# Relative attention on eight cores: the shifted reads are asked for by GpSimd instead of SyncE

## The chip, the cores and the metric

The kernel runs on the 8 cores of one Trainium2 chip. Each core owns one batch element of the result, and computes some layers for all eight. A time is in microseconds (us) of the device, for the slowest core, from the start to the end of one execution. PE is TensorE, ACT is ScalarE, DVE is VectorE, POOL is GpSimd, SP is SyncE; PEld is the loading of PE's weights.

## What is computed

The model is a chain of eight layers, each followed by a residual sum and a layer norm. The change lies in the first, an attention with relative positions, of 8 batch elements, 16 heads of 8 features and 512 positions:

```python
content_score = jnp.einsum('bhsp,bhtp->bhst', q + u, k)
pos_score = jnp.einsum('bhsp,htp->bhst', q + v, pos)
pos_score = _relative_shift(pos_score)
score = (content_score + pos_score) / jnp.sqrt(jnp.float32(P))
weights = jax.nn.softmax(score, axis=-1)
out = jnp.einsum('bhst,bhtp->bhsp', weights, val)
```

`_relative_shift` pads every row of `pos_score` by one column, lays the rows out one after the other and reads them again with another row length: row s is moved by an amount that depends on s.

## The kernel before

`relative_attention` (L762) handles 128 heads (8 batch elements by 16) one after the other; head g has TB = 4 tiles of 128 query rows and 512 keys. Every engine has its program written out by hand as a loop over steps i from -6 to 130, and works at several heads in one step:

- PE, in step i, makes the content scores of head i+1 and i+2 (`content`, L975, into a ring of three PSUM banks), the position scores of head i+5 (`position`, L964, into `p_ps`) and turns the weights of heads i-1 and i (`turn`, L983).
- ACT, in step i and tile by tile, takes the exponentials of head i+1 (L1073) and copies the position scores of head i+5 from PSUM to `pc` (`keep`, L1080). In the steps whose number leaves 3 when divided by 4 it also makes three tensors `full` for a later group of heads, with an Identity (L1047): `qu`, `qv` and the keys. `full` has two buffers, so the third waits for POOL to be done with the first (L1046).
- DVE adds content score and shifted position score of head i+1 and keeps the row maximum (`score`, L1109), and copies the turned weights out of PSUM (L1116). `score` of a head needs the data of the shifted read in `rel`.
- POOL, in step i, masks the keys of head i+3 (`mask`, L901, L906; three buffers `own_k`), and in the steps that leave 3 it splits the three `full` tensors into halves of 16 bits (`split`, L882, with the two instructions L890 and L899).
- SP makes the shift through memory. `write` (L923) takes the copies of head g in `pc` to one of AHEAD = 5 scratch arrays in HBM, in four transfers by 32 partitions (L929); `read` (L931) brings the array back as 1 MB with a row step that is one element shorter (L935), into one of RINGS = 3 buffers `rel`. A read needs all four writes of its head landed (`out_done`), and the scores of head g-3, which used the same buffer (`s_ready`). A write needs the scratch array's last read landed (`rel_ready`), which is five heads back.

Each engine takes its instructions strictly in this order. SP's is: the four writes of head g, then the read of head g - SP_AHEAD, with SP_AHEAD = 1:

```python
for g in range(HEADS + SP_AHEAD):
    if g < HEADS:
        write(g)
    if g >= SP_AHEAD:
        read(g - SP_AHEAD)
```

The order of POOL's step is: the mask, then the splits that `attention_schedule` (L734) puts into it. Semaphores count: `pc_ready` the copies, `c_ready` the content scores, `split_ready` the splits, `own_k_ready` the masks. Everything after this layer (from L2264) is untouched.

Of the kernel before, what the change touches and what calls it, by code (L numbers as in the profile page):

```python
# [20 lines left out]
TB = S // P  # L21
# [673 lines left out]
HEADS = B * H  # L695


AHEAD = 5
RINGS = 3
KEPT = 3  # L700
WIN = S + P
SP_AHEAD = 1
QUAD = 32
PARTS = P // QUAD
EXS = 3
# [56 lines left out]
def relative_attention(nc, m, tag, a, scratch, shared_consts):  # L762
# [5 lines left out]
    with nc.cleanup_on_exit():  # L768
# [12 lines left out]
        with nc.cleanup_on_exit():  # L781
# [8 lines left out]
            with nc.Block() as block:  # L790
                @block.sync
                def _(sp):
                    for dst, src in consts:
                        sp.dma_start(dst[:], a[src]).then_inc(loaded, 16)
                    for dst, src in late[:3]:
                        sp.dma_start(dst[:], a[src]).then_inc(rest_loaded, 16)
# [47 lines left out]
        rel = [sb(f"rel{u}", [P, TB, S]) for u in range(RINGS)]  # L844
# [16 lines left out]
        out_done = [sem(f"out_done{u}") for u in range(AHEAD)]  # L861
        rel_ready = [sem(f"rel_ready{u}") for u in range(RINGS)]
        rows = [scratch[u].rearrange("(t p c) -> p t c", p=P, c=WIN) for u in range(AHEAD)]
        slanted = [bass.AP(scratch[u].tensor, P - 1, [[WIN - 1, P], [P * WIN, TB], [1, S]]) for u in range(AHEAD)]
# [6 lines left out]
        with nc.Block() as block:  # L871
            @block.gpsimd
            def _(pool):

                for u in range(KEPT):
                    nc.gpsimd.memset(pc[u][:, :, WIN - 1:WIN], 0.0).then_inc(zeroed, 1)
                for j in range(GROUPS):
                    nc.gpsimd.memset(qv[j][:, S:S + 2], 0.0).then_inc(zeroed, 1)
                for u in range(2):
                    nc.gpsimd.memset(vals[u][:], 1.0).then_inc(zeroed, 1)  # L880

                def split(operand):  # L882

                    kind, b, j = operand
                    n = operand_at[operand]
                    dst, mark = {"qu": (qu, lo_of_q), "qv": (qv, lo_of_q), "k": (kk, lo_of_k)}[kind]
                    pool.wait_ge(full_ready, n + 1)
                    if n >= 2:
                        pool.wait_ge(split_ready, n - 1)
                    nc.gpsimd.tensor_scalar(high[n % 2][:], full[n % 2][:], mark, None, ALU.mult).then_inc(high_ready, 1)  # L890
                    pool.wait_ge(high_ready, n + 1)
                    if b >= 1:

                        g = (b - 1) * H + MEMBERS * (j + 1)
                        if kind == "k":
                            pool.wait_ge(own_k_ready, g)
                        else:
                            pool.wait_ge(c_ready if kind == "qu" else p_ready, TB * g)
                    nc.gpsimd.tensor_tensor(dst[j][:, 0:S], full[n % 2][:], high[n % 2][:], ALU.add).then_inc(split_ready, 1)  # L899

                def mask(g):  # L901
                    b, j, c = head_of(g)
                    pool.wait_ge(split_ready, operand_at["k", b, j] + 1)
                    if g >= OWNS:
                        pool.wait_ge(c_ready, TB * (g - OWNS + 1))
                    nc.gpsimd.tensor_scalar(own_k[g % OWNS][:], kk[j][:], marks[:, 2 + c:3 + c], None, ALU.mult).then_inc(own_k_ready, 1)  # L906

                for i in range(first, last + 1):
                    if i >= 0 and i + OWNS < HEADS:
                        mask(i + OWNS)  # L910
                    for job in steps.get(i, ()):
                        if job[0] == "q":
                            split(("qu", *job[1:]))
                            split(("qv", *job[1:]))
                        elif job[0] == "k":
                            split(job)
                    if i == first:
                        for g in range(OWNS):
                            mask(g)

            @block.sync
            def _(sp):
                def write(g):  # L923
                    sp.wait_ge(pc_ready, TB * (g + 1))
                    if g >= AHEAD:
                        sp.wait_ge(rel_ready[(g - AHEAD) % RINGS], 16 * ((g - AHEAD) // RINGS + 1))
                    for n in range(PARTS):
                        part, cols = slice(n * QUAD, (n + 1) * QUAD), slice(P - (n + 1) * QUAD, P - n * QUAD + S)
                        sp.dma_start(rows[g % AHEAD][part, :, cols], pc[g % KEPT][part, :, cols]).then_inc(out_done[g % AHEAD], 16)  # L929

                def read(g):  # L931
                    sp.wait_ge(out_done[g % AHEAD], PARTS * 16 * (g // AHEAD + 1))
                    if g >= RINGS:
                        sp.wait_ge(s_ready, TB * (g - RINGS + 1))
                    sp.dma_start(rel[g % RINGS][:], slanted[g % AHEAD]).then_inc(rel_ready[g % RINGS], 16)  # L935

                sp.wait_ge(zeroed, KEPT + GROUPS + 2)
                for g in range(HEADS + SP_AHEAD):
                    if g < HEADS:
                        write(g)  # L940
                    if g >= SP_AHEAD:
                        read(g - SP_AHEAD)
                for u in range(RINGS):
                    sp.wait_ge(rel_ready[u], 16 * ((HEADS - u + RINGS - 1) // RINGS))

# [1468 lines left out]
```

## Time and profile before

| | us |
|---|---|
| median of three runs (lowest, highest) | 2697.67 (2694.72, 2743.48) |
| the profiled execution | 2690.92 |
| its span on the slowest core, core 7 | 2689.1 |
| spans of the eight cores | 2653.5 to 2689.1 |
| busy on core 7: PE, DVE, ACT, POOL | 2169.0, 1900.3, 1747.9, 1296.3 |
| relative attention on core 7: first and last score | 62.8 and 967.3 |

The span runs from the first to the last instruction of a core; the rows below are of core 7. An engine's busy time is the sum over the program, and stages differ in what holds them: the share of DMA, for one, is over nine tenths in the first third of the span and about two tenths behind it. Issuing a DMA does not count as busy time of the engine that issues it. The rows of SP are issues, with the time that issuing took, not the time of the transfer; the time to landing is told apart. Idle time of an engine is named after the semaphore that came last by the profile, and a wait for several can be put down to the wrong one.

### The profile page before, as it was taken

How to read it: one execution, taken by the hardware profiler on the slowest of the kernel's cores; microseconds unless marked ns; L12 is line 12 of the kernel's file. 1: busy time of each engine (PE TensorE's matmuls, PEld its weight loads, DVE VectorE, ACT ScalarE, POOL GpSimd, SP SyncE). 2: the span in 40 equal slices, each digit the busy share in tenths (PEclk: the TensorE clock that was granted, in tenths of full speed). 3: DMA queues.
4: the chain of work that ended last, by engine and by line, in shares of the span. 5: the costliest groups of instructions: out<-in, count | busy, mean ns of one | idle time of the engine just before them, and what ended most of it. 6: DMA issues, size and time to landing. Idle time of an engine off the chain costs nothing. (4 is left out here: it accounts for less than half of the span.)

```text
span 2689.1 us, 49998 instructions; the slowest of 8 cores (2653.5 to 2689.1 us)
## 1 busy us (share of the span) xinstructions
PE 2169.0 (81%) x17330; PEld 1273.6 (47%) x17330; DVE 1900.3 (71%) x3191; ACT 1747.9 (65%) x3536; POOL 1296.3 (48%) x849
## 2 busy tenths in 40 slices
PE   3888888988988978677777776997888988898856
PEld 1444444444444434444444443665555646464533
DVE  2677777777777855899999998226675758576642
ACT  3888877887888856567676765325665657465612
POOL 4645544544545205688888887103241524233220
PEclk7999999999999999899999999778999999899966
DMA  4999999999999920202020100402222222223200
GB/s 133 320 313 303 308 282 299 314 291 303 302 307 323 312 86 8 41 6 37 2 41 2 25 2 9 123 1 61 64 74 67 69 74 60 76 50 89 58 1 4
DMA packets 196998, 352.29 MB, mean 131 GB/s; under 512 B 25446, under 2 KB 43756, under 8 KB 194988
## 3 DMA queue, kind: packets, MB, share of 16 engines
q1 hardware_dynamic: 195308, 346.40, 43.4%
q8 instruction: 140, 2.29, 0.4%
q10 hardware_dynamic: 1440, 2.70, 0.3%
q14 instruction: 110, 0.90, 0.1%
HBM read 161.84 MB, written 142.87 MB: 113 GB/s over the span
## 5 line engine op out<-in xcount | busy, mean ns | idle before, releaser
L666 POOL TENSOR_TENSOR l1a_prob<-l1a_ex,l1a_rec 128x1024 f32<-128x1024 f32 x256 | 514.9, 2012 | 84.0 <-ACT l1a_rec L623 84.0
L1109 DVE CUSTOM_DVE_ANT_0 l0a_s<-l0a_ring_psum,l0a_rel 128x512 f32<-128x512 f32 x512 | 350.9, 686 | 236.4 <-PE l0a_ring_psum L981 162.3
L1080 ACT ACTIVATE l0a_pc<-l0a_pps_psum 128x640 f32<-128x640 f32 x512 | 356.4, 697 | 90.3 <-PE l0a_pps_psum L972 87.6
L1073 ACT ACTIVATE l0a_ex<-l0a_s,l0a_ntop 128x512 f32<-128x512 f32 x512 | 368.6, 720 | 64.0 <-DVE l0a_ntop L1109 56.5
L988 PE MATMUL l0a_ring_psum<-model_ident,l0a_ex 128*128 128x128 f32 x2048 | 321.8, 281 | 73.3 <-DVE l0a_ntop L1109 70.6
L615 ACT ACTIVATE l1a_ex<-l1a_s_psum 128x1024 f32<-128x1024 f32 x256 | 262.7, 1027 | 177.8 <-PE l1a_s_psum L530 177.3
L1116 DVE COPY l0a_et<-l0a_ring_psum 128x512 f32<-128x512 f32 x512 | 351.6, 688 | 7.6 <-PE l0a_ring_psum L988 5.5
L580 DVE TENSOR_REDUCE l1a_top<-l1a_s_psum 128x128 bf16<-128x1024 f32 x256 | 311.0, 1215 | 8.1 <-PE l1a_s_psum L523 8.1
L587 DVE TENSOR_REDUCE l1a_total<-l1a_ex 128x128 f32<-128x1024 f32 x256 | 309.5, 1209 | 2.5 <-ACT l1a_ex L615 2.4
L906 POOL TENSOR_SCALAR l0a_own_k<-l0a_kk,l0a_marks 128x512 f16<-128x512 f16 x128 | 199.4, 1564 | 227.5 <-PE l0a_ring_psum L981 227.4
L988 PEld LDWEIGHTS l0a_ring_psum<-model_ident,l0a_ex 128*128 128x128 f32 x2048 | 234.2, 143 | 155.3 <-DVE l0a_ntop L1109 97.8
L530 PE MATMUL l1a_s_psum<-l1a_top,l1a_minus 128*128 128x512 bf16 x512 | 156.6, 388 | 160.7 <-DVE l1a_top L580 160.6
L890 POOL TENSOR_SCALAR l0a_high<-l0a_x,l0a_marks 128x512 f16<-128x512 f32 x96 | 150.1, 1563 | 221.6 <-ACT l0a_x L1047 221.6
L1976 ACT ACTIVATE l2fa_ex<-l2fa_s_psum,l2fa_ntop,l2fa_scq 128x128 f32<-128x128 f32 x384 | 171.6, 458 | 122.0 <-DVE l2fa_ntop L2066 121.9
L981 PE MATMUL l0a_ring_psum<-l0a_own_k,l0a_qu 128*128 128x512 f16 x512 | 200.6, 392 | 7.7 <-DVE l0a_ntop L1109 7.7
L523 PEld LDWEIGHTS l1a_s_psum<-l1a_own_q,l1a_kk 128*128 128x128 f16 x2048 | 137.5, 99 | 69.0 <-issue 8.8
L971 PE MATMUL l0a_pps_psum<-l0a_pos,l0a_qv 128*128 128x128 f16 (+3 forms) x512 | 156.3, 306 | 16.9 <-ACT l0a_pc L1080 13.5
L545 PE MATMUL l1a_o_psum<-l1a_prob,l1a_own_v 128*32 128x128 f32 x4096 | 166.2, 280 | 3.8 <-POOL l1a_prob L666 3.8
L2012 POOL TENSOR_TENSOR l2fa_ksum<-l2fa_cos_partk,l2fa_sin_partk 128x512 f32<-128x512 f32 x48 | 65.0, 1354 | 206.8 <-DVE l2fa_sin_partk L2041 129.3
L523 PE MATMUL l1a_s_psum<-l1a_own_q,l1a_kk 128*128 128x128 f16 x2048 | 158.0, 221 | 7.7 <-DMA l1a_own_q<-l1a_q_lo 7.5
L972 PE MATMUL l0a_pps_psum<-l0a_pos,l0a_qv 128*128 128x512 f16 (+3 forms) x512 | 156.6, 306 | 0.0
L2022 POOL TENSOR_TENSOR l2f_kt<-l2fa_ksum,l2fa_rn 64x512 f32<-64x512 f32 x96 | 124.3, 1295 | 50.4 <-issue 18.8
(340 smaller groups left out, 4170.9 us busy)
## 6 DMA issues: line engine op xcount, KB each, us to landing
scratch<-l0a_pc SPq DMA_DIRECT2D x512, 272.0 KB, 6.1
l0a_rel<-scratch SPq DMA_DIRECT2D x128, 1024.0 KB, 9.5
l2fa_swappedk<-l2fa_rawk SPq DMA_DIRECT2D x192, 64.0 KB, 2.0
l2fa_swappedq<-l2fa_rawq SPq DMA_DIRECT2D x192, 64.0 KB, 2.0
l2f_wqkv<-in_L_ffn_Wqkv SPq DMA_DIRECT2D x6, 1536.0 KB, 7.7
l2f_vev<-l2fa_v SPq DMA_DIRECT2D x48, 128.0 KB, 2.3
l1fw_w<-in_L_ffn_w SPq DMA_DIRECT2D x16, 256.0 KB, 6.0
l2f_wo<-in_L_ffn_Wo SPq DMA_DIRECT2D x6, 512.0 KB, 9.0
```

What stands on the lines that cost most here:

```text
L523: last = nc.tensor.matmul(s_ps[n % SLOTS][:, b, :], kk[g % 2][:, ts(b * TB + k, P)], own_q[c][:, ts(b * TB + q, P)], start=(b % HALF == 0) ...
L580: nc.vector.tensor_reduce(top[n % SLOTS][:], s_ps[n % SLOTS][:].rearrange("p b q -> p q b"), AX.X, ALU.max).then_inc(top_ready, 1)
L587: nc.vector.tensor_reduce(total[n % EXS][:], ex[n % EXS][:], AX.X, ALU.add).then_inc(total_ready, 1)
L615: nc.scalar.activation(ex[n % EXS][:], s_ps[n % SLOTS][:].rearrange("p b q -> p q b"), ACT.Exp, scale=inv_scale).then_inc(ex_ready, 1)
L666: nc.gpsimd.tensor_tensor(prob[n % PROBS][:].rearrange("p b q -> p q b"), ex[n % EXS][:], rec[n % EXS][:].rearrange("p (q b) -> p q b", b= ...
L906: nc.gpsimd.tensor_scalar(own_k[g % OWNS][:], kk[j][:], marks[:, 2 + c:3 + c], None, ALU.mult).then_inc(own_k_ready, 1)
L981: nc.tensor.matmul(ring[content_place(TB * g + t) % RING][:], qu[j][:, ts(t, P)], own_k[g % OWNS][:], start=True, stop=True).then_inc(c_re ...
L988: done = nc.tensor.transpose(ring[turn_place(TB * g + k) % RING][:, ts(t, P)], ex[g % EXS][t][:, ts(k, P)], m.ident[:])
L1073: nc.scalar.activation(ex[g % EXS][t][:], s[t][:], ACT.Exp, scale=-1.0, bias=ntop[:, g % 2, t:t + 1]).then_inc(ex_ready, 1)
L1080: nc.scalar.activation(pc[g % KEPT][:, t, :], p_ps[t % 2][:, first_col:first_col + WIN], ACT.Copy).then_inc(pc_ready, 1)
L1109: nc.vector.tensor_tensor_reduce(s[t][:], ring[content_place(TB * g + t) % RING][:], rel[g % RINGS][:, t, :], 1.0, 3.0e38, ALU.add, ALU.mi ...
L1116: nc.vector.tensor_copy(et[g % MEMBERS][k][:], ring[turn_place(TB * g + k) % RING][:]).then_inc(et_ready, 1)
```

## The change

`read` moves from SP's program into POOL's, word for word but for the engine. In step i POOL now does the mask of head i+3, then the read of head i+3 (READ_AHEAD = 3), then the splits of the step; READ_AHEAD takes the place of SP_AHEAD. SP's loop has only the writes left, and SP still waits at its end for the last reads. The waits of the read are the same two, and the first three reads stand in the steps -3, -2 and -1. Buffers, transfers and all other programs stay as they are.

```diff
-SP_AHEAD = 1
+READ_AHEAD = 3
...
+                def read(g):
+                    pool.wait_ge(out_done[g % AHEAD], PARTS * 16 * (g // AHEAD + 1))
+                    if g >= RINGS:
+                        pool.wait_ge(s_ready, TB * (g - RINGS + 1))
+                    pool.dma_start(rel[g % RINGS][:], slanted[g % AHEAD]).then_inc(rel_ready[g % RINGS], 16)
+
                 for i in range(first, last + 1):
                     if i >= 0 and i + OWNS < HEADS:
                         mask(i + OWNS)
+                    if 0 <= i + READ_AHEAD < HEADS:
+                        read(i + READ_AHEAD)
                     for job in steps.get(i, ()):
...
-                def read(g):
-                    sp.wait_ge(out_done[g % AHEAD], PARTS * 16 * (g // AHEAD + 1))
-                    if g >= RINGS:
-                        sp.wait_ge(s_ready, TB * (g - RINGS + 1))
-                    sp.dma_start(rel[g % RINGS][:], slanted[g % AHEAD]).then_inc(rel_ready[g % RINGS], 16)
-
                 sp.wait_ge(zeroed, KEPT + GROUPS + 2)
-                for g in range(HEADS + SP_AHEAD):
-                    if g < HEADS:
-                        write(g)
-                    if g >= SP_AHEAD:
-                        read(g - SP_AHEAD)
+                for g in range(HEADS):
+                    write(g)
```

## Rows read from the trace of the kernel before

**Rows 1.** Busy time by stretch: us, busy (count) per engine, PEclk, DMA share, GB/s.

```profile
0.00:970.00 970.00, 814.48 (x4882) 427.99 (x4882) 694.35 (x1627) 753.75 (x1214) 461.02 (x333) 0.97 0.93 290
```

**Rows 2.** Busy time in two stretches inside relative attention; columns as above.

```profile
70.00:170.00 100.00, 85.34 (x523) 45.53 (x522) 75.45 (x178) 84.42 (x137) 58.83 (x42) 0.98 0.99 312
...
470.00:570.00 100.00, 91.14 (x560) 47.81 (x558) 75.58 (x174) 83.23 (x136) 54.90 (x39) 0.98 0.96 305
```

**Rows 3.** Line L1109: its instructions; what ended the idle time before them.

```profile
L1109 DVE CUSTOM_DVE_ANT_0 l0a_s<-l0a_ring_psum,l0a_rel x512: 677/685/693, 62.8 to 967.3; 128x512 f32<-128x512 f32 x171
...
  PE l0a_ring_psum L981: 162.3, 190
  issue: 36.8, 15
  DMA l0a_rel<-scratch: 36.1, 14
```

**Rows 4.** Timeline of SyncE, 488 to 512 us: start us, us, instruction.

```profile
488.66 1.06 SPq L935 DMA_DIRECT2D l0a_rel<-scratch  x1
491.60 3.23 SPq L929 DMA_DIRECT2D scratch<-l0a_pc  x4
495.24 1.22 SPq L935 DMA_DIRECT2D l0a_rel<-scratch  x1
498.83 3.58 SPq L929 DMA_DIRECT2D scratch<-l0a_pc  x4
502.51 1.04 SPq L935 DMA_DIRECT2D l0a_rel<-scratch  x1
...
509.83 0.89 SPq L935 DMA_DIRECT2D l0a_rel<-scratch  x1
```

**Rows 5.** Line L935: landing of the reads issued at 488.66 and at 502.51.

```profile
DMA to landing us min/median/max: 9.3/9.3/9.3
...
DMA to landing us min/median/max: 8.4/8.4/8.4
```

**Rows 6.** Timeline of DVE, first scores of heads 60, 61 and 63.

```profile
491.51 0.69 DVE L1109 CUSTOM_DVE_ANT_0 l0a_s<-l0a_ring_psum,l0a_rel 128x512 f32<-128x512 f32 x1 [1.12 <-PE l0a_ring_psum L981]
...
498.03 0.69 DVE L1109 CUSTOM_DVE_ANT_0 l0a_s<-l0a_ring_psum,l0a_rel 128x512 f32<-128x512 f32 x1 [1.39 <-PE l0a_ring_psum L981]
...
511.04 0.69 DVE L1109 CUSTOM_DVE_ANT_0 l0a_s<-l0a_ring_psum,l0a_rel 128x512 f32<-128x512 f32 x1 [0.18 <-PE l0a_ring_psum L981]
```

**Rows 7.** Waits of SyncE: line, releaser, us in total, times, longest.

```profile
SPq L929 <- ACT l0a_pc L1080: 310.6, 125, 5.5
...
SPq L935 <- DMA scratch<-l0a_pc: 54.1, 41, 4.8
```

**Rows 8.** Line L935, all reads: ns min/median/max of issuing; time to landing.

```profile
L935 SPq DMA_DIRECT2D l0a_rel<-scratch x128: 376/991/1862, 52.4 to 952.4; - x128
...
DMA to landing us min/median/max: 6.3/9.5/12.0
```

**Rows 9.** Timeline of POOL, 477 to 512 us.

```profile
487.99 1.56 POOL L906 TENSOR_SCALAR l0a_own_k<-l0a_kk,l0a_marks 128x512 f16<-128x512 f16 x1 [3.93 <-PE l0a_ring_psum L981]
495.68 1.56 POOL L890 TENSOR_SCALAR l0a_high<-l0a_x,l0a_marks 128x512 f16<-128x512 f32 x1 [6.13 <-ACT l0a_x L1047]
497.33 1.16 POOL L899 TENSOR_TENSOR l0a_qu<-l0a_x,l0a_high 128x512 f16<-128x512 f32 x1
...
504.03 3.11 POOL L906 TENSOR_SCALAR l0a_own_k<-l0a_kk,l0a_marks 128x512 f16<-128x512 f16 x2
```

**Rows 10.** Timeline of ACT, 493 to 512 us.

```profile
498.12 0.69 ACT L1080 ACTIVATE l0a_pc<-l0a_pps_psum 128x640 f32<-128x640 f32 x1
498.70 0.69 ACT L1047 ACTIVATE l0a_x<-l0a_om_psum,l0a_cols 128x512 f32<-128x512 f32 x1
```

**Rows 11.** Line L899: the splits of `qu` from 60 to 970 us.

```profile
L899 POOL TENSOR_TENSOR l0a_qu<-l0a_x,l0a_high x30: 1151/1159/1164, 59.2 to 866.4; 128x512 f16<-128x512 f32 x30
```

**Rows 12.** DMA issues of the page: KB each, median us to landing.

```profile
scratch<-l0a_pc SPq DMA_DIRECT2D x512, 272.0 KB, 6.1
```

## The prediction

> **What bounds the kernel now.** I began with the stretches of the program, to find the stage of the change. Relative attention fills the first 970 us of 2689, and there DMA is busy 93% of the time at 290 GB/s [rows 1]. Of the profiled execution 2689.1 us lie between its first and last instruction and 1.8 us around them (2690.92); the median of the runs is 2697.67, so I make the sum against 2690.92 and add 6.75 to compare it with the runs.
>
> Next, two stretches inside the stage [rows 2]. DMA is busy 96 to 99% at 305 to 312 GB/s, PE 85 to 91%, ACT 83 to 84%, DVE 75%, POOL 55 to 59%. DMA is the fullest resource, and what remains to be gained by feeding it better is 1 to 4% of 900 us; I take 3%, 27 us.
>
> Then the list of what DVE waited for at L1109, the sum of content and position score [rows 3]: 162.3 us are put down to PE, 36.8 to "issue", 36.1 to the read `l0a_rel`. The name of the releaser misleads. The read of head 61 starts at 488.66 [rows 4] and lands 9.3 us later [rows 5], at 497.96; the first score of head 61 starts at 498.03 after 1.39 us of idle time put down to PE [rows 6]. So here the score starts 0.07 us after its data. Head 63: read at 502.51, landed 8.4 us later at 510.9, score at 511.04 [rows 4, 5, 6]. Reads set the pace at such heads; the reader should see that a read lands just in time, and that one which comes later stops DVE.
>
> Why no earlier? SyncE issues, in order, the four writes of head g+1 and then the read of head g. It waits 310.6 us for the copies of ACT (125 times) and 54.1 us, in 41 of the reads, for a write to land [rows 7]. Its issuing is not full; its order and the landing are what hold a read.
>
> **The change part by part.** *SyncE loses 128 reads.* Each took 0.99 us of issuing in the median, 0.38 to 1.86 [rows 8]. SyncE idles 310.6 us for ACT anyway [rows 7], and a write starts as soon as its copies are done, so this gives nothing by itself. The 54.1 us of waiting move along with the reads to POOL.
>
> *POOL gains 128 waits and 128 issues.* Its trace has no DMA, so the price x of one read on POOL is unknown. The nearest rows are SyncE's issues of the same transfer: 0.38, 0.99 and 1.86 us [rows 8]. I take 1.0, the median of the same read, and keep both ends. That load fits: 128 x 1.0 us over the stage adds about 14 us to the 55 busy us of 100, and 1.86 us would add 26 [rows 2].
>
> The Trainium skill ("DMA: Bandwidth & Descriptors", Specifications) gives about 1 us to the first byte for a DMA from GpSimd and about 0.6 us for one from SyncE, a rule against this change. No row here shows a DMA from GpSimd; by that rule alone an estimate of 0.4 us more on each of 30 late reads would be 12 us, and the sum below would come to about 2720.
>
> *Order on POOL, three heads of four.* POOL does mask(i+3), read(i+3), then the operand splits of step i. The read needs the landing of its writes and the scores of head g-3. For head 62 the mask starts at 487.99 and ends at 489.55 [rows 9], long before SyncE's read at 495.24. SyncE's fourth write of head 63 ended at 491.60 + 3.23 = 494.83 [rows 4], so it then waited 0.41 us: the writes of head 62 landed at about 495.2. POOL can't read earlier either, and no time is won. Behind the waiting read stand the splits.
>
> *The splits wait behind the read.* POOL's first split of that step started at 495.68 [rows 9]. With the read before it, it starts at 495.24 + x when that is later: a delay d = x - 0.44, so 0.56 us for x = 1.0, nothing for 0.38, 1.42 for 1.86. Who waits for it? `full` has two buffers, so ACT's third Identity (L1047, the keys) needs the split of `qu` done. That ended at 497.33 + 1.16 = 498.49, and ACT started the keys at 498.70 [rows 9, 10], directly behind its copy at 498.12. The cover is 0.2 us at most. I charge d in full, since ACT works in order: 0.56 us in each of the 30 steps with splits (30 splits of `qu` in the trace [rows 11]), 17 us.
>
> *The read behind the splits is late.* In the next step mask(63) can't start before the last split, at 504.03, and ends at 505.59 [rows 9]. SyncE had read head 63 at 502.51, so POOL's read comes 3.08 + d later: at 506.15 for x = 1.0. It lands between 6.3 us (the fastest read of the trace) and 8.4 us (this head's own) later [rows 5, 8], at 512.45 to 514.55, against a score at 511.04: 1.4 to 3.5 us late, 2.45 in the middle. For x = 0.38 this is 0.85 to 2.95, for 1.86 (d, and an issue 0.87 us longer than the one within those landings) 3.1 to 5.2. The row that this part is nearest to is the middle: the writes of head 64, issued from 498.83 [rows 4], are then mostly out of the way, which speaks for the fast end, while DMA is 96% busy, which speaks for the slow one.
>
> *What goes against it.* If DVE stops at head 63, heads 60 and 61 of the next four find their data landed: their waits of 1.12 and 1.39 us, and 0.18 at head 63 itself, fall away [rows 6], 2.7 us in four heads. The reads after head 63 are a little earlier: mask(64) ends at 504.03 + 3.11 + 0.56 + 1.0 = 508.7 against SyncE's read at 509.83. I count nothing for that, as DMA is full.
>
> **Sum.** Per four heads 2.45 - 2.7 = -0.25 us, times 30 is -8; ACT's delay +17; together +9 on 2690.92, 2700 for a profiled execution, and about **2707** as a median of the runs. In x, one microsecond more costs two at the late read and one at the split: the sum is 30 x (0.31 + 3 (x - 1)). For x = 0.38 it would be -46, which the full DMA cuts to -27; for 1.86 it is +87.
>
> **Rivals.** *POOL's issue is dear.* One mechanism: POOL's time for a read stands twice ahead of the late read and once ahead of ACT's keys. From x = 1.5 us the sum passes +54 us, 2%; at 1.86 it is 2690.92 + 87 + 6.75 = 2785. For it: POOL would issue 512 rows of 2 KB that SyncE needed up to 1.86 us for [rows 8]. Against it: half of SyncE's issues took 0.99 or less.
>
> *Two queues help the reads.* In SyncE's queue a read stands behind four writes of 272 KB [rows 12] issued in the 3.2 us before. Where it goes past them, its landing falls from 9.5 us towards 6.3 [rows 8], which covers the 3.08 us of lateness, and the waits of 2.7 us in four heads go as well. The floor is the full DMA: -27 us, 2671; with transfers that also run better together -50, 2648, a gain just under 2%. Against it: the order in which full DMA engines serve adds no capacity, and the read needs writes that this order makes later. The Trainium skill ("DMA: Bandwidth & Descriptors", Queues, rings and completion order) states that each DMA engine goes round-robin over the queues with work, packet by packet, which is this case; the trace before has all of these transfers in one queue and can't show it.
>
> *The transfers are hidden anyway.* If DMA alone sets the stage, reads issued a few microseconds later change nothing: 2698. For it: 96 to 99% busy [rows 2]. Against it: the scores that start 0.1 us behind a landing.
>
> **How the numbers follow.** The forecast with its near surroundings (x from 0.8 to 1.4, 2690 to 2745) has 0.45, the hidden transfers 0.13, dear issuing 0.30, two queues that help 0.12. A measurement of this kernel can tell about 2% from no change, 54 us. Faster by more takes the better end of the second rival and beyond: 0.04. Slower by more is dear issuing and a little of the forecast's upper edge: 0.32. Within 2%: 0.64. The range runs from 2671, the full-DMA floor, to 2785, the dear end: 0.06 below, 0.13 above. The forecast's own range is 2690 to 2745.
>
> **What would show it.** Right: SyncE's rows have writes alone; POOL's mask behind the last split is followed at once by a read, some 3 to 4 us later against the write of the next head than SyncE's; the first scores of every fourth head (59, 63, 67) wait 1.4 to 3.5 us, those of the others hardly; ACT's keys at the Identity line start 0.5 us later against their copy, behind `qu`. A POOL issue of 1.5 us or more, with POOL over 75 busy us of 100, shows the first rival; a median landing under 7.5 us with DVE's waits at the scores well under 235 us the second; a changed order with DMA at 97% and the same 905 us the third. The prediction would be wrong if POOL's issue costs several microseconds, or if DMA serves two queues better or worse than one.

## The result, and the profile after

The changed kernel is slower: 2743.14 us median (2739.81 to 2795.67), the kernel before 2696.19 us in the same job, ratio 1.0212 [1.0173, 1.0251]. Executions in which one die ran at a lower clock are left out of all ratios below, and where most executions of a kernel were of that kind its profiled time stands in place of a median. The profiled execution took 2745.97 us; its slowest core is core 1, span 2744.2 us.

Busy time by stretch (us, busy (count) of PE, PEld, DVE, ACT, POOL, PEclk, DMA share, GB/s), of the kernel after; these answer to [rows 1, 2]:

```profile
0.00:1020.00 1020.00, 819.16 (x4825) 445.19 (x4829) 685.84 (x1600) 750.51 (x1203) 560.94 (x461) 0.93 0.86 275
70.00:170.00 100.00, 79.05 (x456) 44.48 (x455) 65.78 (x153) 76.35 (x123) 62.60 (x50) 0.91 0.87 273
470.00:570.00 100.00, 84.64 (x524) 45.59 (x521) 70.83 (x163) 77.79 (x125) 63.04 (x51) 0.93 0.88 285
100.00:900.00 800.00, 672.74 (x4071) 370.85 (x4069) 569.16 (x1305) 624.10 (x1003) 461.97 (x371) 0.95 0.88 285
```

DMA is no longer full: 0.87 and 0.88 where it was 0.99 and 0.96 [rows 2]. No engine took its place; all but POOL are less busy per 100 us, and POOL's rows here count its issues of reads as busy time (102.4 us over the program), unlike SyncE's. In the last row's stretch the kernel before has 0.97 at 304 GB/s. Per unit of busy share DMA moves no less (285/0.88 = 324 GB/s against 304/0.97 = 313); it stands idle more.

The scores, line L1108 after (L1109 before); this answers to [rows 3]:

```profile
L1108 DVE CUSTOM_DVE_ANT_0 l0a_s<-l0a_ring_psum,l0a_rel x512: 679/684/693, 65.6 to 1029.4; 128x512 f32<-128x512 f32 x171
...
  PE l0a_ring_psum L980: 144.9, 165
  issue: 112.3, 29
  DMA l0a_rel<-scratch: 29.3, 4
```

The last score starts at 1029.4 for 967.3, 62 us later; behind it the program takes 2744.2 - 1029.4 = 1714.8 us, for 1721.8 before. The whole loss lies in relative attention. "issue" grew from 36.8 to 112.3 us. Such a wait is again one for a read: the first score of head 59 starts at 516.70 after 3.85 us put down to "issue", and its read landed at 516.58.

GpSimd's reads, line L912 after: ns min/median/max of issuing, what ended POOL's idle time ahead of them, time to landing. It answers to [rows 8]:

```profile
L912 POOL DMA_DIRECT2D l0a_rel<-scratch x128: 797/797/957, 55.6 to 1017.3; - x128
...
  DMA scratch<-l0a_pc: 181.5, 48
  PE l0a_ring_psum L980: 69.3, 8
...
DMA to landing us min/median/max: 5.7/9.2/12.5
```

The queues of the page after (packets, MB, share of 16 engines) and its issues (KB each, median us to landing), for [rows 12]:

```profile
q1 hardware_dynamic: 127724, 212.17, 25.4%
q0 software_dynamic: 34816, 134.23, 16.3%
...
scratch<-l0a_pc SPq DMA_DIRECT2D x512, 272.0 KB, 6.8
l0a_rel<-scratch POOLq DMA_DIRECT2D x128, 1024.0 KB, 9.2
```

So x, GpSimd's time for a read, is 0.80 us. A read lands no later than before (9.2 for 9.5); the writes do, 6.8 us for 6.1.

POOL's timeline after, around the splits of one step (start us, us, instruction, [idle <-releaser]); it answers to [rows 9]:

```profile
494.87 0.80 POOL L912 DMA_DIRECT2D l0a_rel<-scratch  x1 [0.76 <-DMA scratch<-l0a_pc]
497.70 1.55 POOL L890 TENSOR_SCALAR l0a_high<-l0a_x,l0a_marks 128x512 f16<-128x512 f32 x1 [2.02 <-ACT l0a_x L1046]
...
506.04 1.56 POOL L906 TENSOR_SCALAR l0a_own_k<-l0a_kk,l0a_marks 128x512 f16<-128x512 f16 x1
507.55 0.80 POOL L912 DMA_DIRECT2D l0a_rel<-scratch  x1
508.40 1.57 POOL L906 TENSOR_SCALAR l0a_own_k<-l0a_kk,l0a_marks 128x512 f16<-128x512 f16 x1
509.92 0.80 POOL L912 DMA_DIRECT2D l0a_rel<-scratch  x1
...
522.09 0.80 POOL L912 DMA_DIRECT2D l0a_rel<-scratch  x1 [9.47 <-PE l0a_ring_psum L980]
```

The reads are those of heads 58, 59, 60 and 61. Head 59's stands behind the splits and the mask, 1.7 us after its writes landed (505.87); head 60's follows 2.4 us later, then none for 12 us. The writes of head 61 were issued from 508.00, just behind the read of head 59, and landed at 521.79, after 13.8 us; its read goes 0.3 us later (the idle time named after PE ends with that landing). Before, the writes of head 61 took 8.2 us.

**The stage as a loop.** From the traces I worked out, for heads 16 to 115 and as a mean over all eight cores of each profiled execution, five times that follow each other: from ACT's last copy of head g to the landing of its writes, from there to the issue of the read, to its landing, to the first score, and to the last copy of head g+4. Together they are four steps, so a microsecond more in the loop is a quarter of one in a head's step.

```
us               copies to   to read   to its    to first  to copies  step
                 writes land  issued   landing    score    of g+4     (sum/4)
before              9.20       1.47      9.38      0.77      7.66      7.12
after              10.21       1.12      9.19      1.88      7.69      7.52
```

The other view is DVE's idle time ahead of the first score of a head, by the head's place in a group of four (head 60 is a first, head 63 a fourth):

```
us per head      first   second   third   fourth    sum
before            1.79     1.37    0.71     0.69    4.57
after             0.81     2.17    0.64     2.44    6.05
```

1.48 us more in each of 32 groups is 47 us, as much as the difference of the medians. Over the eight cores of the two profiled executions the spans differ by 61 us in the mean, so this view does not hold all of it. The fourth head is late, as forecast. The second is too: its 0.80 us more take back most of the 0.98 us that the first gained. From the first issue of a head's writes to the last landing it took 8.6, 8.6, 9.8 and 9.7 us in the four places before; now it takes 8.1, 12.0, 9.1 and 11.6.

### The profile page after: what moved, and what is told of

It is laid out like the page before. It is cut to its first block and busy times, and to the rows that moved or that the text cites. A ratio compares the mean times of both kernels' runs of the same rounds, so it can differ in the third digit from the quotient of the medians.

```text
span 2744.2 us, 49998 instructions; the slowest of 8 cores (2713.2 to 2744.2 us)
## 1 busy us (share of the span) xinstructions
PE 2169.3 (79%) x17330; PEld 1284.8 (47%) x17330; DVE 1907.5 (70%) x3191; ACT 1747.3 (64%) x3536; POOL 1396.8 (51%) x977
## 3 DMA queue, kind: packets, MB, share of 16 engines
q1 hardware_dynamic: 127724, 212.17, 25.4%
q0 software_dynamic: 34816, 134.23, 16.3%
## 5 line engine op out<-in xcount | busy, mean ns | idle before, releaser
L1108 DVE CUSTOM_DVE_ANT_0 l0a_s<-l0a_ring_psum,l0a_rel 128x512 f32<-128x512 f32 x512 | 351.0, 686 | 289.7 <-PE l0a_ring_psum L980 144.9
L987 PE MATMUL l0a_ring_psum<-model_ident,l0a_ex 128*128 128x128 f32 x2048 | 336.5, 290 | 120.6 <-DVE l0a_ntop L1108 118.7
L987 PEld LDWEIGHTS l0a_ring_psum<-model_ident,l0a_ex 128*128 128x128 f32 x2048 | 249.6, 149 | 196.8 <-DVE l0a_ntop L1108 141.5
L912 POOL DMA_DIRECT2D l0a_rel<-scratch x128 | 102.4, 800 | 292.1 <-DMA scratch<-l0a_pc 181.5
L980 PE MATMUL l0a_ring_psum<-l0a_own_k,l0a_qu 128*128 128x512 f16 x512 | 206.9, 404 | 8.0 <-DVE l0a_ntop L1108 8.0
```

Of the source, the lines that this page charges most:

```text
L980: nc.tensor.matmul(ring[content_place(TB * g + t) % RING][:], qu[j][:, ts(t, P)], own_k[g % OWNS][:], start=True, stop=True).then_inc(c_re ...
L987: done = nc.tensor.transpose(ring[turn_place(TB * g + k) % RING][:, ts(t, P)], ex[g % EXS][t][:, ts(k, P)], m.ident[:])
L1108: nc.vector.tensor_tensor_reduce(s[t][:], ring[content_place(TB * g + t) % RING][:], rel[g % RINGS][:, t, :], 1.0, 3.0e38, ALU.add, ALU.mi ...
```

## The experiments

Two theories stood against each other from the start. **Place**: the loss is the read that stands behind GpSimd's mask and splits. **Queue**: the loss is that the reads have left SyncE's queue, so that the writes land later, wherever GpSimd issues them.

**Place alone (sp_gated), in the kernel before.**

```diff
                 def read(g):
                     sp.wait_ge(out_done[g % AHEAD], PARTS * 16 * (g // AHEAD + 1))
+                    sp.wait_ge(own_k_ready, g + 1)
```

> The kernel before, with the reads still on SyncE, but each read of head g also waits until GpSimd has masked the keys of head g, so it comes no earlier than GpSimd could issue it behind its splits. Theory of the place (the read of every fourth head stands behind three splits and a mask, and comes some 3 us late): most of the loss comes back without any DMA on GpSimd, 2720 to 2745 us. Rival, the queue (reads in a queue of their own share the DMA engines with the writes, and the writes land later): nothing is in a second queue, so 2690 to 2710 us.

Measured: ratio 1.011 [1.0066, 1.0155], profiled 2715.11 us. The fourth head waits 2.04 us for 0.69, the others as before (1.57, 1.39, 0.72). A read behind the masks costs half of the loss, with all transfers still in one queue. One thing more comes with this edit: SyncE stands at the held read, so the writes behind it go late too. Those of the second and third heads land 10.2 and 11.2 us after their copies, for 8.6 and 9.8 in the kernel before. The 1.1% is the price of both.

**Queue alone (pool_short and its control sp_short).** From the second batch element on the splits leave out all but 8 of their 512 columns, in the changed kernel and, as a control, in the kernel before.

```diff
+                    wide = S if b == 0 else 8
...
-                    nc.gpsimd.tensor_scalar(high[n % 2][:], full[n % 2][:], mark, None, ALU.mult).then_inc(high_ready, 1)
+                    nc.gpsimd.tensor_scalar(high[n % 2][:, 0:wide], full[n % 2][:, 0:wide], mark, None, ALU.mult).then_inc(high_ready, 1)
...
-                    nc.gpsimd.tensor_tensor(dst[j][:, 0:S], full[n % 2][:], high[n % 2][:], ALU.add).then_inc(split_ready, 1)
+                    nc.gpsimd.tensor_tensor(dst[j][:, 0:wide], full[n % 2][:, 0:wide], high[n % 2][:, 0:wide], ALU.add).then_inc(split_ready, 1)
```

> The changed kernel with GpSimd's operand splits cut from 512 to 8 columns from the second batch element on (the result is then wrong, the semaphores and the rest of the work stay). Theory of the place: nothing long stands ahead of a read any more, so the loss goes: within 10 us of the kernel before with the same short splits, or faster. Rival, the queue: reads still share the DMA engines with the writes, so 35 to 55 us above the kernel before with short splits.

> The kernel before with the same short splits (8 of 512 columns from the second batch element on): the base for the run above. Both theories: SyncE's reads don't stand behind the splits, so little moves, 2685 to 2705 us; a few us less if ScalarE's wait for the first split counted.

Measured: pool_short 1.0102 [1.0015, 1.0189], sp_short 0.9986 [0.9938, 1.0033]. Short splits alone change nothing that the runs show; with reads on GpSimd that stand behind little more than a mask there, 1.2% are lost (the difference of the two). The same stretch in both, 100 to 900 us, sp_short first:

```profile
100.00:900.00 800.00, 707.90 (x4399) 378.26 (x4398) 613.96 (x1412) 665.42 (x1081) 219.45 (x277) 0.99 0.97 309
```

```profile
100.00:900.00 800.00, 684.55 (x4182) 365.05 (x4180) 583.74 (x1343) 637.14 (x1035) 296.86 (x385) 0.97 0.92 293
```

In pool_short a read is issued 0.3 to 0.6 us after its writes have landed, by the mean of each of the four places (one read in ten later than 1 us), so few are late through GpSimd. The fourth head's wait is gone (0.60 us), but the second's is 3.17.

**The read ahead of the mask (read_first).** In each step of the changed kernel.

```diff
-                    if i >= 0 and i + OWNS < HEADS:
-                        mask(i + OWNS)
                     if 0 <= i + READ_AHEAD < HEADS:
                         read(i + READ_AHEAD)
+                    if i >= 0 and i + OWNS < HEADS:
+                        mask(i + OWNS)
```

> The changed kernel with GpSimd's read ahead of the mask in every step instead of behind it. Theory of the place: the late read stands behind the splits alone and comes 1.6 us earlier, so a third to a half of the loss of 47 us returns: 2718 to 2732 us. Rival, the queue: the transfers share the engines as before, 2735 to 2750 us.

Measured: no ratio; the profiled execution took 2719.14 us (after: 2745.97) and one other 2731.25. Both lie in the place theory's range, so a part of the loss does seem to hang on the mask alone. By its trace the waits are those of pool_short: 0.77, 3.19, 0.63 and 0.66 us. What 1.6 us of mask less does to the median was not measured.

**The late read in front of the last split (in_splits).** In the changed kernel, for each fourth head.

```diff
-                    if 0 <= i + READ_AHEAD < HEADS:
+                    early = lambda g: g >= MEMBERS and g % MEMBERS == READ_AHEAD and any(job[0] == "k" for job in steps.get(g - READ_AHEAD - 1, ()))
+                    if 0 <= i + READ_AHEAD < HEADS and not early(i + READ_AHEAD):
                         read(i + READ_AHEAD)
...
                             split(("qv", *job[1:]))
+                            if early(i + READ_AHEAD + 1):
+                                read(i + READ_AHEAD + 1)
```

> The changed kernel, with the read of each fourth head issued by GpSimd between the operand split of the positions' q and that of the keys, a step earlier than in the changed kernel, where it stands behind all splits; the splits behind it start 0.8 us later. Place theory (half of the change's 1.02 is that reads stand behind GpSimd's masks and splits, as the kernel before with its reads held back to the same masks showed with 1.011): most of that half comes back, 2710 to 2728 us, and the reads of these heads no longer wait for the end of the splits. Queue theory (reads in a queue of their own take transfer time from the writes, wherever they are issued): the writes of other heads become the late ones, as with the reads ahead of the masks; 2728 to 2745 us.

Measured: 2742.27 us, ratio 1.0196 [1.0128, 1.0263]: nothing came back. GpSimd's waits (engine, line <- releaser: us, times, longest):

```profile
POOL l0a_rel L912 <- DMA scratch<-l0a_pc: 279.6, 71, 10.2
```

181.5 us in the changed kernel: GpSimd now stands at that read until its writes land, and the keys' split behind it. The fourth head's wait fell to 0.46 us, the first's rose to 1.55, the second's to 2.51. In time that is the queue theory's outcome, but the run does not part the two theories, as the edit brought a cost of place of its own. DVE's waits ahead of first scores fell by 0.91 us in four heads, while ACT's wait ahead of the keys' Identity rose from 0.11 to 0.51 us and DVE's wait ahead of the third score of a head from 0.25 to 0.44 us.

**The late read back on SyncE (hybrid).** Three reads of four stay on GpSimd.

```diff
+        of_sp = lambda g: g % MEMBERS == MEMBERS - 1
...
-                    if 0 <= i + READ_AHEAD < HEADS:
-                        read(i + READ_AHEAD)
+                    if 0 <= i + READ_AHEAD < HEADS and not of_sp(i + READ_AHEAD):
+                        read(pool, i + READ_AHEAD)
...
+                    if g >= 1 and of_sp(g - 1):
+                        read(sp, g - 1)
```

> The changed kernel, with the reads of each fourth head (those that stand behind GpSimd's splits) back on SyncE, behind the next head's writes as in the kernel before; the other three of four stay on GpSimd. Place theory for half of the change: these reads no longer wait for the splits' end, at no cost to the splits, and half comes back: 2705 to 2725 us, with no read more than 2 us behind the landing of its writes. Queue theory for the whole: three of four reads still go beside the writes in a queue of their own, 2725 to 2745 us.

Measured: 2732.03 us, in the queue theory's range. The ratio is 1.0154 [1.0099, 1.021], between no loss and the whole; its interval overlaps that of the changed kernel. The fourth head waits 0.49 us, the second 3.37. Three times (read_first, in_splits, hybrid) the lateness of the fourth head was mended, by 1.8, 2.0 and 2.0 us, and about 1.0, 1.1 and 1.3 us of it turned up at the first and second heads.

**Packets (narrow_short), on pool_short.** Rows of 513 elements, to make GpSimd's packets smaller.

```diff
-        rel = [sb(f"rel{u}", [P, TB, S]) for u in range(RINGS)]
+        rel = [sb(f"rel{u}", [P, TB, S + 1]) for u in range(RINGS)]
...
-        slanted = [bass.AP(scratch[u].tensor, P - 1, [[WIN - 1, P], [P * WIN, TB], [1, S]]) for u in range(AHEAD)]
+        slanted = [bass.AP(scratch[u].tensor, P - 1, [[WIN - 1, P], [P * WIN, TB], [1, S + 1]]) for u in range(AHEAD)]
```

> The changed kernel with the short operand splits (8 of 512 columns from the second batch element on, so its output is not the reference's), and with reads of 513 elements in a row for 512, so that the trace's packets of GpSimd's queue should be 2052 bytes for 4096. It stands beside the same kernel with 512, 2731 us. If the two queues share by packets, the larger packet giving the reads the larger share, the writes now get half and land within 10 us for all heads: 2700 to 2720 us. If the packet's size gives no share, 2725 to 2740 us, with writes of 11 to 12 us in every second head as now.

Measured: ratio 1.0152 [1.0109, 1.0194], no better than pool_short. But the edit did not do what it was for; the queue has as many packets as before:

```profile
q0 software_dynamic: 34816, 134.49, 16.6%
```

Whether the packets' size matters is left open.

**One read at a time (one_read), on pool_short.**

```diff
                 def read(g):
...
+                    if g >= 1:
+                        pool.wait_ge(rel_ready[(g - 1) % RINGS], 16 * ((g - 1) // RINGS + 1))
```

> The changed kernel with the short operand splits (8 of 512 columns from the second batch element on, so its output is not the reference's), and each read also waits until the read before it has landed: never two reads in flight. It stands beside the same kernel without that wait, 2731 us. If the loss of the second queue is that two reads at once leave the writes behind them too little, the writes land within 9 us for all four heads of a group and the time falls to 2700 to 2715 us. If it is that a read in a queue of its own goes beside writes that it should go behind, one read does so too, and each now starts later: 2731 to 2850 us, with the reads landing in 6 to 7 us and DVE's wait for them longer than in the kernel without the wait.

Measured: 2936.89 us, ratio 1.094 [1.0861, 1.1019], beyond both. The landing of the reads at their line, and then GpSimd's longest group of waits:

```profile
DMA to landing us min/median/max: 5.5/8.4/11.4
```

```profile
POOL l0a_rel L915 <- DMA l0a_rel<-scratch: 604.3, 97, 9.5
```

One read with nothing but writes beside it still takes 8.4 us, so reads one after the other make a step of 8.96 us. The loop needs two reads in flight. Whether two at once are what leaves the writes too little is not settled: here the writes took 8.8 to 9.6 us in all four places, near the 9 us of that theory, but what the reads lost hid any gain.

**A dearer issue (pool_dear), in the changed kernel.**

```diff
+                    if g >= 1:
+                        pool.wait_ge(spared, g)
+                    nc.gpsimd.tensor_scalar(spare[:], pos[0][:, 0:S // 2], marks[:, 2:3], None, ALU.mult).then_inc(spared, 1)
                     pool.dma_start(rel[g % RINGS][:], slanted[g % AHEAD]).then_inc(rel_ready[g % RINGS], 16)
```

> The changed kernel, with an operation of 256 columns on GpSimd that nothing uses (about 0.8 us) ahead of each read, as if the issue of a read cost 1.6 us for 0.8. By the prediction's sum, 30 steps in which GpSimd's splits end 3 x 0.8 us later for ScalarE's keys: 72 us over the changed kernel, about 2815 us. If the splits' end has a cover of more than that, or the writes set the pace, 2743 to 2765 us; if every head pays, through the read that is issued later, up to 128 x 0.8 = 102 us, 2845 us.

Measured: 2826.77 us, ratio 1.0513 [1.0464, 1.0562], 84 us over the changed kernel. The operation that was added, at its line, and the list of waits of GpSimd's splits:

```profile
L915 POOL TENSOR_SCALAR l0a_spare<-l0a_pos,l0a_marks x128: 912/922/1373, 56.1 to 1102.5; 128x256 f16<-128x256 f16 x128
```

```profile
POOL l0a_high L891 <- ACT l0a_x L1050: 123.4, 32, 7.9
```

It took 0.92 us for 0.8, and 30 x 3 x 0.92 is 83 us: the total agrees with the prediction's slope in x. Its parts do not, so the agreement is in part luck. The splits still wait for ACT's copy, 32 times, so the read does not delay them; the fourth head alone waits 5.99 us for 2.44, 3.9 us for one of x, and the second waits 1.1 us less.

**How many bytes, how many pieces (parts_2, parts_8), in the kernel before.**

```diff
-QUAD = 32
+QUAD = 64
```

and 16 for parts_8.

> The kernel before, with each head's writes in two pieces of 64 rows and 576 columns: 1152 KB written a head for 1088, 3.0% more bytes written and read. If the transfers set the pace, 27 us over before: 2715 to 2730 us, ratio 1.010, with the DMA share still at 0.97 or over. If they do not, 2690 to 2700 us with a DMA share that rises instead.

> The kernel before, with each head's writes in eight pieces of 16 rows and 528 columns for four of 32 rows and 544: 1056 KB written a head for 1088, with 1024 read as before, 1.5% fewer bytes. If the transfers set the pace of the kernel before (DMA share 0.97 from 100 to 900 us), its first stage of some 905 us shrinks by as much, 13 us: 2680 to 2690 us, ratio 0.995. If the pace is set by the loop of score, write and read and not by bytes, no change, 2690 to 2700 us; if the number of issues costs (four more a head on SyncE), slower, 2700 to 2720 us.

Measured: parts_2 1.0041 [1.0003, 1.0079], less than half of the 1.010 that 3.0% more bytes should cost if bytes alone set the pace, with a DMA share of 0.98 from 100 to 900 us. It takes longer to land (10.44 us a read for 9.38) and wins part of that back in the order: the read is issued 0.22 us after its writes for 1.47, as two issues are done sooner than four. parts_8, with 1.5% fewer bytes, took 2722.34 us in its profiled execution. SyncE's timeline there:

```profile
506.16 6.80 SPq L929 DMA_DIRECT2D scratch<-l0a_pc  x8
513.05 0.67 SPq L935 DMA_DIRECT2D l0a_rel<-scratch  x1
```

Eight issues take 5.6 to 6.8 us in this stretch, and a read starts 3.50 us in the mean behind the landing of its writes for 1.47, though it then lands sooner (8.09 us for 9.38). So the transfers' bytes are only part of the pace; when a read may start counts too.

**The old order in two queues (in_order), on pool_short.** SyncE counts the heads whose writes it has issued, and GpSimd's read of head g waits for head g+1.

```diff
                 def read(g):
...
+                    pool.wait_ge(issued, min(g + 2, HEADS))
                     pool.dma_start(rel[g % RINGS][:], slanted[g % AHEAD]).then_inc(rel_ready[g % RINGS], 16)
...
                 for g in range(HEADS):
                     write(g)
+                    sp.sem_inc(issued, 1)
```

> The changed kernel with the short operand splits (8 of 512 columns from the second batch element on, so its output is not the reference's), in which GpSimd's read of head g also waits until SyncE has issued the four writes of head g+1, as the read stood behind them in the kernel before: the same order of issue as before, with the reads in GpSimd's queue. It stands between the kernel before with the same short splits (ratio 0.9986) and the same kernel without this wait (1.0102). Order theory (what the queue costs is that a read is no longer behind the next head's writes): the loss goes, 2693 to 2705 us, ratio 0.998 to 1.002, writes landed in 8 to 10 us for all four heads of a group. Sharing theory (reads in a queue of their own take part of the transfer time from writes that were issued ahead of them): the loss stays or grows, 2725 to 2745 us, ratio 1.010 to 1.017, with DMA share below 0.93 from 100 to 900 us.

Measured: ratio 1.0135 [1.0061, 1.0209], profiled 2725.11 us. Landing of the writes at their line, the stretch from 100 to 900 us, and GpSimd's longest waits, each on its slowest core:

```profile
DMA to landing us min/median/max: 2.9/6.1/12.6
```

```profile
100.00:900.00 800.00, 691.12 (x4187) 368.23 (x4186) 585.89 (x1346) 639.68 (x1036) 298.82 (x385) 0.97 0.94 294
```

```profile
POOL l0a_rel L915 <- SPq L945: 162.4, 52, 7.0
POOL l0a_rel L915 <- DMA scratch<-l0a_pc: 146.4, 30, 8.6
```

Each theory got a half. The landings are those of the order theory: 6.1 us in the median as in the kernel before (pool_short 7.2), and 8.3, 8.5, 10.6 and 10.2 us for a head's writes in the four places (pool_short 9.1, 10.9, 8.3, 12.0). So late writes do not come from a second queue as such, but from reads that go out ahead of them. The time, though, stayed, and so it is not shown that the late writes are what the second queue costs. The loop says where a part of it went:

```
us               copies to   to read   to its    to first  to copies  step
                 writes land  issued   landing    score    of g+4     (sum/4)
sp_short            9.04       1.55      9.19      0.77      7.67      7.06
pool_short         10.07       0.45      9.16      1.97      7.79      7.36
in_order            9.44       2.16      8.94      0.91      7.75      7.30
```

The rows' data no longer lie 1.97 us unused ahead of a score, but the read is issued 0.6 us later behind its writes' landing than by SyncE. Most of that is the handing over: where SyncE's fourth write is issued after that landing, GpSimd's read starts 0.61 us (median) after the end of that issue, and SyncE's own read 0.10 us after it. DVE's waits come to 4.90 us in four heads for sp_short's 4.32: 0.58 x 32 = 19 us, of some 40 that the ratios give (1.0135 - 0.9986). The rest is open: cores 3 and 6 of the profiled execution took 2723 and 2720 us, the other six 2689 to 2702.

## Why the prediction was right, and where not

The forecast was 2707 us, its own range 2690 to 2745; measured were 2743.14 us and 2.1%, at the upper edge. With x = 0.80, as measured, the prediction's sum is 30 x (0.31 - 0.6) = -9 us, 2689. The sum was thus 54 us short, and the nearness of 2707 is in part luck of the value taken for x. So is the place inside the range: its upper edge belongs to x = 1.4, and the time came there with x = 0.80. The prediction also has two workings for a cheap read that do not agree. The lateness that it gives for x = 0.38 is less by d alone (0.56 us), while the slope takes off 2 x 0.62 = 1.24 us. By the first way x = 0.80 makes the read 2.25 us late and the sum 30 x (2.25 + 0.36 - 2.7) = -3 us, 2695.

*What bounds the kernel.* That reads set the pace at scores held, and that DMA was fullest too. That full DMA then caps what order can do is where it went astray: a changed order emptied DMA to 0.88.

*POOL's issue.* 0.80 us, within the bounds (0.38 to 1.86) and below the 1.0 taken. The rival of dear issuing needs 1.5 us; it is out, and its slope is right (pool_dear).

*Three heads of four: "no time is won".* Wrong in its sense. The reads of first and second heads were issued earlier against the landing (1.4 and 0.3 us behind it for 2.3 and 1.1), since nothing held them behind the next head's writes any more. Later writes came with it, and in_order, where a read stands behind them again, has them in time.

*The splits behind the read, +17 us.* Did not happen: ACT waits 0.11 us ahead of the keys' Identity for 0.08 before, over all cores. GpSimd waits for ACT's copy ahead of the splits in the changed kernel as well:

```profile
POOL l0a_high L890 <- ACT l0a_x L1046: 83.6, 31, 7.0
```

That wait was 6.13 us long in the one step that I had read [rows 9]; I took its end for a fixed time and put the read behind it.

*The read behind the splits.* Right in place and nearly in size: for x = 0.80 the middle is 2.45 - 2 x 0.2 = 2.05 us late, and the fourth head waits 2.44 us. Against the next head's writes the read goes 3.4 us later than before (6.8 us behind their first issue for 3.4), as forecast. sp_gated, where the writes behind a held read are late as well, was 1.1% slower.

*"What goes against it", 2.7 us in four heads: the step that failed.* I let the waits of heads 60 and 61 vanish once DVE stopped at head 63. The first head's fell by 0.98 us, the second's grew by 0.80, the third's fell by 0.07, and the fourth head's old 0.69 us are inside its 2.44: 0.94 us of relief in all, so 30 x 1.76 = 53 us of it were not there. With the read 0.39 us later than the 2.05 (12 us) and nothing for the splits (11 us less) that makes up the 54 us. The missing step is that the writes of a second head are issued among two reads that stand close together (508.00 us, between the reads at 507.55 and 509.92). The prediction had this in hand when it argued against the second rival ("the read needs writes that this order makes later"), and charged nothing for it.

*The rivals.* Two queues did not help: the reads land in 9.2 us for 9.5 and the writes later. The Trainium skill ("DMA: Bandwidth & Descriptors", Queues, rings and completion order) has each DMA engine go round the queues with work, packet by packet. Here is what the traces show beside it, over all cores, worked out from the packets in the time when two reads and one head's writes were under way: the writes got about 270 of 361 GB/s before, 79 of 296 in the changed kernel, 105 of 304 in pool_short and 283 of 359 in in_order, with the same two queues as pool_short (a read counted from the end of its issue). The share followed the order of issue. Whether the engines take turns while both queues have packets is not shown by it: by the order of the packets, a read's first one comes 1.9 us (median) after its issue in in_order, when the writes issued ahead of it have had that long. The same page's Specifications gives a later first byte for GpSimd's DMAs; the landings from issue, which contain it, show no such loss. *The transfers are hidden anyway* is out by the DMA share, 0.88 for the 0.97 that it asked for.

TensorE's granted clock fell from 0.97 to 0.93 in the stage, as a mean of its two levels: it stood at the lower one (1.2 GHz) for 133 of the first 1000 us, for 65 before, with TensorE busy 79 and 85 us of 100 where it had been busy 85 and 91 [rows 2]. The last part of the loop, from a score to the copies of head g+4, which runs over TensorE and ACT, took 7.69 us for 7.66, so no price of that is seen; it was not tried by itself.

## What to carry to other kernels

A queue's program order is also a priority: SyncE's four writes of the next head ahead of a read held the read up to 2.3 us behind the landing it waited for, and kept the next head's writes in time, and no wait in the code said so. Before a transfer moves to another engine, write down what it stood behind and what stood behind it, and charge the later landing of the transfers that it now overtakes, even where the DMA engines are full. How much of the time such late transfers cost stayed open here: in in_order they were in time again and the kernel was no faster. And do not subtract waits elsewhere because a new wait arises: in three variants here that mended one head's lateness, half or more of it came back at others.

## What was not expected of the hardware

GpSimd's issue of a read of 512 rows of 2 KB took 797 ns in the median and 957 at most, while SyncE's took 376 to 1862 for the same transfer [rows 8]. GpSimd's queue moved its 134.23 MB in 34816 packets, 3855 bytes each; in SyncE's queue the same reads made 195308 - 127724 = 67584 packets of 1986 bytes. And a read with no other read beside it was hardly faster, 8.4 us for 9.2.
